# Sparse graph attention on one core: strided row tiles, inputs laid out turned, and a shorter slot schedule

**Profile.** One profiled execution on the slowest core, in us unless ns is written; L12 is line 12 of the kernel. 1 busy time (PEld: TensorE's weight loads), 2 busy tenths in 40 slices (PEclk: granted clock), 3 DMA queues, 4 the chain that ended last, 5 costly groups with the idle time before them and its releaser, 6 DMA issues.

```text
span 269.9 us, 4456 instructions
## 1 busy us (share of the span) xinstructions
PE 203.4 (75%) x1150; PEld 162.5 (60%) x1150; DVE 188.6 (70%) x857; ACT 171.6 (64%) x348; POOL 135.0 (50%) x164
## 2 busy tenths in 40 slices
PE   1899999767294647887988789697688787888470
PEld 1688888645273435775776668476467664666350
DVE  5377676465173575976887998798677888997661
ACT  2158876965545338749596896977587754464351
POOL 7812111100048628757686877873674077677000
PEclk9999999968668697999899999799959997999975
DMA  7999999999999999999999999999995033244112
GB/s 177 346 426 427 432 424 427 430 435 425 434 426 418 416 418 419 414 416 422 411 416 415 423 418 410 428 415 413 419 358 198 35 96 95 77 127 107 46 58 84
DMA packets 23547, 88.94 MB, mean 330 GB/s; under 512 B 7334, under 2 KB 15967, under 8 KB 19424
## 3 DMA queue, kind: packets, MB, share of 16 engines
q1 hardware_dynamic: 13648, 75.76, 68.1%
q0 software_dynamic: 5760, 12.86, 13.6%
q10 hardware_dynamic: 4112, 0.02, 0.9%
HBM read 84.26 MB, written 8.42 MB: 343 GB/s over the span
## 4 chain that ended last, share of the span: by engine, by line
DMA 34%; PE 26%; issue 13%; DVE 10%; POOL 8%; ACT 6%; POOLq 1%; SPq 0%; DVEq 0%; ACTq 0%
DMA adjb<-in_adj 16%; PE out_ps L455 9%; DMA G<-wh_rows,J 8%; POOL G L426 8%; DMA wh_rows<-Wh 7%; PE pack_ps L514 4%; ACT mask L600 4%; PE out_ps L494 3%; DMA X<-in_x 2%; PE a_ps L447 2%; PE info_bank L481 2%; PE out_ps L496 2%; PE out_ps L492 2%; DVE wsb L876 1%; PE a_ps L523 1%
## 5 line engine op out<-in xcount | busy, mean ns | idle before, releaser
L426 POOL DMA_INDIRECT G<-wh_rows,J x96 | 103.4, 1077 | 47.9 <-issue 22.8
L600 ACT ACTIVATE mask<-adjb,neg_half 128x1536 bf16<-128x1536 int32 x64 | 98.4, 1565 | 22.9 <-DMA adjb<-in_adj 17.0
L514 PE MATMUL pack_ps<-mask,bit_w 128*128 128x256 bf16 x512 | 72.6, 304 | 26.0 <-ACT mask L600 17.8
L514 PEld LDWEIGHTS pack_ps<-mask,bit_w 128*128 128x128 bf16 x512 | 54.0, 108 | 44.1 <-ACT mask L600 22.6
L876 DVE CUSTOM_DVE_ANT_0 wsb<-G,Wh 128x256 f32<-128x256 f32 x64 | 26.6, 418 | 22.0 <-DMA G<-wh_rows,J 21.8
L494 PE MATMUL out_ps<-G,dg 128*128 128x257 f32 x128 | 34.9, 398 | 0.0
L455 PE MATMUL out_ps<-WT,xT 128*128 128x256 f32 x128 | 34.0, 390 | 0.2
L494 PEld LDWEIGHTS out_ps<-G,dg 128*128 128x128 f32 x128 | 25.8, 202 | 4.1
L616 ACT ACTIVATE dg<-ident,wm 128x128 f32<-128x128 f32 x64 | 22.0, 391 | 8.0 <-DVE wm L900 4.2
L638 ACT ACTIVATE we<-sim 128x6 f32<-128x6 f32 x16 | 3.3, 206 | 36.5 <-DVE sim L895 36.5
L523 PE MATMUL a_ps<-Wh,R 128*128 128x256 f32 x64 | 21.2, 416 | 4.9 <-DVE dot L876 3.4
(11 more groups left out here) (115 smaller groups left out, 302.3 us busy)
## 6 DMA issues: line engine op xcount, KB each, us to landing
adjb<-in_adj SPq DMA_DIRECT2D x32, 2048.0 KB, 17.3
wh_rows<-Wh POOLq DMA_DIRECT2D x8, 516.0 KB, 16.8
X<-in_x SPq DMA_DIRECT2D x4, 1024.0 KB, 10.3
out<-X SPq DMA_DIRECT2D x32, 128.0 KB
G<-wh_rows,J POOLq DMA_INDIRECT x96, 7.3
wsb<-in_L_gnn_W SPq DMA_DIRECT2D x1, 256.0 KB, 3.1
adj_d<-in_adj ACTq DMA_DIRECT2D x1, 16.0 KB, 11.8
```

Of the source, the lines that this page charges most:

```text
L426: pool.indirect_dma_start(out=G[:, g, c, :], out_offset=None, in_=wh_rows, in_offset=bass.IndirectOffsetOnAxis(ap=J[:, t, c:c + 1].bitcast ...
L514: pe.matmul(pack_ps[t % 2][:, 0:WORDS], bit_w[:, q, :], mask[:, t % 2, q * WORDS:q * WORDS + WORDS], start=q == 0, stop=False)
L600: part = act.activation(mask[:, t % 2, lo:lo + QA // 2], adjb[:, t % NA, lo:lo + QA // 2], ACT.Sign, bias=neg_half[:, 0:1])
```

**Old kernel.**

- median of 3 runs: 270.99 us (270.9 to 271.35)
- the profiled execution: 271.63 us
- its span: 269.9 us
- busy: PE, DVE, ACT, POOL: 75%, 70%, 64%, 50%
- moved by DMA: 88.94 MB in 23547 packets, 15967 of them under 2 KB
- chain that ended last: DMA 34%, PE 26%, issue 13%, DVE 10%, POOL 8%, ACT 6%

**Task.**

```python
Wh = h @ W.T                                   # h is x
norms = jnp.linalg.norm(Wh, axis=1, keepdims=True)
sim = Wh @ Wh.T / (norms * norms.T + 1e-8)
mask = (adj > 0) | jnp.eye(N, dtype=bool)
alpha = jax.nn.softmax(jnp.where(mask, sim, -jnp.inf), axis=1)
x = _layernorm(x + alpha @ Wh)                 # eps 1e-5
```

**Modification.** Tile t now holds rows t, t + 32, t + 64, ... instead of 128 neighbouring rows, for `x`, `adj`, the output and the stored `Wh`. `X` and `W` are read from turned copies laid out before the launch, so that the projection reads `X` directly; `X` is made rows again afterwards, two tiles at a time, in slots 4 to 19. The projection takes slots 0 to 2. `Wh` is stored in four parts. A list takes two slots and the start of a third, the last four tiles make two batches of two, and `R` is made on VectorE without a matmul. The gather of tile t stands in slot t + 6, and there are 47 slots. VectorE's order inside a slot is new, and ScalarE compares before it spreads.

```diff
-BATCHES = [(t, 4) for t in range(0, 32, 4)]
-PROJ = [14, 6, 6, 6]
-LIST, RANK, SELECT = 2, 3, 4
-PRODUCT, DOT, MASK, SPREAD, SUM, MOMENTS, VAR, SHIFT, OUT = 1, 2, 3, 4, 5, 6, 7, 8, 9
-GATHERS = [t + 8 for t in range(32)]
+BATCHES = [(t, 4) for t in range(0, 28, 4)] + [(28, 2), (30, 2)]
+PROJ = [20, 6, 6]
+ROWS = 4
+AFTER = {"pack": 1, "find": 1, "gather": 6, "product": 7, "dot": 8, "exp": 8, "mask": 9, "spread": 10, "sum": 11,
+         "total": 11, "square": 12, "moments": 12, "var": 13, "shift": 14, "out": 15}
+LISTS = [
+    [[], ["p0"], ["r1", "mn"], ["p1", "sm"], ["r2", "d0", "p2", "d1"], ["r3", "lt"], ["ovr", "v16", "v32"], ["rank"], ["code", "ovk"], []],
+    [[], ["offc", "end"], ["ge"], ["ove", "R"], [], [], ["einf", "s1"], ["hit"], ["hk"], ["red", "sh", "i0"]],
+    [["li", "J"], [], [], [], [], [], [], [], [], []],
+]
...
-    x_t = x.rearrange("(t p) d -> p t d", p=P)
-    adj_t = adj.rearrange("(t p) j -> p t j", p=P)
-    wh_pairs = wh_rows.rearrange("(q p h) d -> p q h d", p=P, h=2)
+    x_t = x.rearrange("(p t) d -> p t d", p=P)
+    adj_t = adj.rearrange("(p t) j -> p t j", p=P)
+    wh_t = wh_rows.rearrange("(p t) d -> p t d", p=P)
...
-                sp.dma_start(X[:, q * XT:q * XT + XT, :], x_t[:, q * XT:q * XT + XT, :]).then_inc(x_loaded[q], 16)
+                sp.dma_start(X[:, q * XT:q * XT + XT, :], turned_x[:, q * XT:q * XT + XT, :]).then_inc(x_loaded[q], 16)
...
-                wait(pe, xT_ready, t + 1)
                 wait(pe, wh_kept, t - 1)
                 for k in range(K):
-                    last = pe.matmul(out_ps[t % 2][:, 0:D], xT[:, t % 2, k * P:k * P + P], WT[:, k, :],
+                    last = pe.matmul(out_ps[t % 2][:, 0:D], X[:, t, k * P:k * P + P], WT[:, k, :],
                                      start=k == 0, stop=k == K - 1)
...
+            def rowed(t):
+                wait(pe, x_kept, t // 2)
+                for j in range(2):
+                    for k in range(K):
+                        last = pe.transpose(x_ps[:, j * D + k * P:j * D + k * P + P], X[:, t + j, k * P:k * P + P], ident[:])
+                last.then_inc(x_rowed, 1)
...
                 if op == "R":
-                    wait(dve, row_done, b + 1)
...
-                    done(dve.tensor_scalar(R[:, b % 3, 0:nb, :].rearrange("p j e -> p (j e)"), row_ps[:, 0:nb * P],
-                                           row_no[:, 0:1], None, ALU.is_equal))
+                    for k in range(nb):
+                        last = dve.scalar_tensor_tensor(out=R[:, b % 3, k, :], in0=edge_no[:], scalar=own[:, k, I_OFF:I_OFF + 1],
+                                                        in1=GE[:, k, :], op0=ALU.is_ge, op1=ALU.subtract)
...
+                place(0)
+                for t in tiles(s, "find"):
+                    find(t, 0)
+                    find(t, 1)
+                place(1)
...
                 for t in pairs(s, "var"):
                     variance(t)
...
+                for t in tiles(s, "total"):
+                    moments(t, 0)
```

More of the change, by code:

```diff
@@ L39 @@
 GR = 8
-PACK, FIND = 1, 1
-BATCHES = [(t, 4) for t in range(0, 32, 4)]
-PROJ = [14, 6, 6, 6]
-LIST, RANK, SELECT = 2, 3, 4
-PRODUCT, DOT, MASK, SPREAD, SUM, MOMENTS, VAR, SHIFT, OUT = 1, 2, 3, 4, 5, 6, 7, 8, 9
-OC_V = 14
-GATHERS = [t + 8 for t in range(32)]
-LIST_OPS = ["p0", "r1", "mn", "p1", "sm", "r2", "d0", "p2", "d1", "r3", "lt", "ovr", "v16", "v32", "ovk",
-            "rank", "code", "offc", "end", "ge", "ove",
-            "R", "einf", "s1", "hit", "hk", "red", "sh", "i0", "li", "J"]
+BATCHES = [(t, 4) for t in range(0, 28, 4)] + [(28, 2), (30, 2)]
[3 more added lines that the diff above has]
+         "total": 11, "square": 12, "moments": 12, "var": 13, "shift": 14, "out": 15}
+OC_V = 14
+LISTS = [
[3 more added lines that the diff above has]
+]
+LIST_OPS = [op for part in LISTS for group in part for op in group]
 def wait(eng, s, v):
@@ L61, in wait, with gnn_layer @@
         eng.wait_ge(s, v)
-def gnn_layer(nc, x, adj, w, out):
+def gnn_layer(nc, x, turned_x, adj, turned_w, out):
     N, D = x.shape
@@ L69, in gnn_layer @@
     XT = T // XC
-    NC = 8
+    NC = 4
     CT = T // NC
@@ L73, in gnn_layer @@
     NB = len(BATCHES)
-    x_t = x.rearrange("(t p) d -> p t d", p=P)
-    adj_t = adj.rearrange("(t p) j -> p t j", p=P)
-    out_t = out.rearrange("(t p) d -> p t d", p=P)
-    w_h = w.rearrange("(h p) d -> p h d", p=P)
+    x_t = x.rearrange("(p t) d -> p t d", p=P)
+    adj_t = adj.rearrange("(p t) j -> p t j", p=P)
+    out_t = out.rearrange("(p t) d -> p t d", p=P)
     wh_rows = nc.dram_tensor("wh_rows", (N, ROW), F32, kind="Internal").ap()
-    wh_pairs = wh_rows.rearrange("(q p h) d -> p q h d", p=P, h=2)
+    wh_t = wh_rows.rearrange("(p t) d -> p t d", p=P)
     batch_of = {}
@@ L85, in gnn_layer, with batches @@
     last = [t0 + nb - 1 for t0, nb in BATCHES]
[L86 to L106, removed]
+    SLOTS = T + AFTER["out"]
     def tiles(s, stage):
-        return [t for t in range(T) if slot_of[stage][t] == s]
+        return [t for t in range(T) if t + AFTER[stage] == s]
     def pairs(s, stage):
-        return [t - 1 for t in range(1, T, 2) if slot_of[stage][t] == s]
+        return [t - 1 for t in range(1, T, 2) if t + AFTER[stage] == s]
+    def batches(s, slot):
+        return [b for b in range(NB) if last[b] + 1 + slot == s]
     def listed(b, op):
@@ L179, in gnn_layer @@
         G = sb("G", [P, GR, CH, ROW])
-        junk = wsb
+        junk = sb("junk", [P, 4, D])
         junk_a = sb("junk_a", [P, 2, D], BF16)
@@ L202, in gnn_layer @@
         info_bank = ps("info_bank", [P, 512])
-        row_ps = ps("row_ps", [P, 512])
+        x_ps = ps("x_ps", [P, 512])
         info_ps = info_bank[:, 0:NT * INFO].rearrange("p (j f) -> p j f", j=NT)
@@ L212, in gnn_layer @@
         x_loaded = [sem(f"x_loaded{q}") for q in range(XC)]
[L213 to L216, removed]
         wh_done = sem("wh_done")
+        x_rowed = sem("x_rowed")
+        x_kept = sem("x_kept")
         wh_kept = sem("wh_kept")
@@ L232, in gnn_layer @@
         off_done = sem("off_done")
-        row_done = sem("row_done")
         info_done = sem("info_done")
@@ L263, in gnn_layer @@
         adj_row = adjb[:, 0, :]
+        adj_cols = adj_row.rearrange("p (q t) -> p t q", t=T)
         norm_row = adjb[:, 1, :].bitcast(F32)
@@ L270, in gnn_layer @@
         sm = sb("sm", [P, 4])
-        u_d = [xT[:, k, :] for k in range(2)]
-        y_d, x_d = [wsb[:, k, :] for k in range(2)]
+        u_d = [junk[:, k, :] for k in range(2)]
+        y_d, x_d = [junk[:, 2 + k, :] for k in range(2)]
         turn_ps, nrow_ps = pack_ps
@@ L320, in projected, with turned @@
             return range(lo, lo + PROJ[s]) if s < len(PROJ) else range(0)
+        def turned(s):
+            return range(2 * (s - ROWS), 2 * (s - ROWS) + 1) if 0 <= s - ROWS < T // 2 else range(0)
         block = ctx.enter_context(nc.Block())
@@ L325, in _ @@
         def _(sp):
-            sp.dma_start(wsb[:], w_h).then_inc(w_loaded, 16)
+            sp.dma_start(WT[:], turned_w).then_inc(w_loaded, 16)
             for q in range(XC):
-                sp.dma_start(X[:, q * XT:q * XT + XT, :], x_t[:, q * XT:q * XT + XT, :]).then_inc(x_loaded[q], 16)
+                sp.dma_start(X[:, q * XT:q * XT + XT, :], turned_x[:, q * XT:q * XT + XT, :]).then_inc(x_loaded[q], 16)
             for i in range(NA):
@@ L372, in _ @@
                                pattern=[[1, P]], channel_multiplier=-1)
-            pool.iota(iota_i[:], pattern=[[1, 2], [2, P]], base=0, channel_multiplier=0).then_inc(pool_c, 1)
+            pool.iota(iota_i[:], pattern=[[1, WORDS]], base=0, channel_multiplier=0).then_inc(pool_c, 1)
             pool.wait_ge(pool_c, 3)
@@ L401, in _ @@
                 pool.wait_ge(norm_kept, c + 1)
-                pool.dma_start(wh_pairs[:, 2 * c:2 * c + 2, :, :],
-                               Wh[:, c * CT:c * CT + CT, :].rearrange("p (q h) d -> p q h d", h=2)).then_inc(rows_stored, 16)
+                pool.dma_start(wh_t[:, c * CT:c * CT + CT, :], Wh[:, c * CT:c * CT + CT, :]).then_inc(rows_stored, 16)
             for k in range(2):
@@ L407, in _, with norms @@
             pool.wait_ge(pool_c, 9)
+            def norms(b):
+                t0, nb = BATCHES[b]
+                wait(pool, info_done, b - 1)
+                pool.tensor_copy(info[:, b % 2, 0:nb, I_NORM], Wh[:, t0:t0 + nb, D + 1]).then_inc(norm_in, 1)
+            norms(0)
+            norms(1)
             pool.wait_ge(rows_stored, 16 * NC)
             for s in range(SLOTS):
[L411 to L414, removed]
                 for t in [t for t in tiles(s, "spread") if t < OC_V]:
@@ L421, in _ @@
                 for t in tiles(s, "gather"):
-                    g = t % GR
-                    wait(pool, list_s, listed(batch_of[t], "J"))
+                    b, g = batch_of[t], t % GR
+                    wait(pool, list_s, listed(b, "J"))
+                    if t == BATCHES[b][0] and b + 2 < NB:
```

(165 more changed lines are left out.)

7 lines of the change are left out of this document (removed).

**Predicted.** The prediction took the adj stream to bound the kernel until about 212 us, then a drain of 57.8 us. Its sum was 271.0 - 2 (stream) - 8 - 4 + 2 (drain) = 259 us, between 251 and 267 us.

**Effect.** Run time went down by 1.2%.

The changed kernel takes 267.72 us (median of 4 runs, 266.45 to 268.2) against 271.17 us for the kernel before beside it (270.9 to 272.23): a ratio of 0.988, with a 95% interval of 0.984 to 0.992. The change makes it 3.4 us faster; 12 us had been forecast. The profiled execution has a span of 265.6 us, where the kernel before had 269.9.

The account below looks back on a forecast made before the run.

Parts of the forecast that it names:

- X in 8 KB packets goes near 429 GB/s, some 5 us sooner: Stream's start: X's 4.2 MB, before at 246 GB/s in 1 KB packets, would go near 429 GB/s, about 5 us sooner.
- The last tile lands near 210 us: End of the adj stream: faster X against earlier gathers and stores, net near 210 us, where it was 212.1 us.
- 3 us on gathers and stores that move ahead of the stream's end: Stream: gathers and stores two slots earlier put more bytes before its end, about 3 us later, an estimate.
- The drain of 57.8 us gets 10 us shorter: Behind the last tile, from 212.1 to 269.9 us: 8 and 4 us saved, some 2 us given back.
- 8 for six gathers fewer behind the last list: Drain: six gathers instead of twelve stand behind the last list, 8 us less.
- 4 for a list a slot sooner: Drain: the last list is ready one slot sooner, some 4 us.
- 2 given back: Drain: VectorE must still walk five slots of 3.5 us between last list and last dots, some 2 us lost.
- Strided tiles may slow the saturated stream by 10%: Rival: tile rows 512 KB apart in DRAM cost the stream about 20 us, giving some 279 us; chance about one in twelve.

**Why the prediction was right and wrong.**

The forecast was 259 us, 12 us less than before; measured were 267.72 us, 3.4 us less. The main cause is a load that the forecast never mentioned. The diagonal of adj, 4096 packets of 4 bytes, used to slip in between the 1 KB packets of X and landed at 11.8 us. With X in 8 KB packets it had far fewer turns, for each queue passes one packet in its turn (551 small ones beside 551 large ones from 4 to 14 us). It landed at 60.1 us, VectorE stood 18.8 us for it in slot 3 (the program is written in slots, each comparing one tile of adj), no buffer of adj was freed, and the DMA engines ran at 296 and 150 GB/s from 54 to 66 us. With those 4096 packets made 128 by reading other entries of adj into the same tile, and everything else as changed, the kernel took 259.76 us: some 8 us of the forecast gain had gone there (8.0 by the medians, 6.8 with each run against the kernel before measured beside it).

Point by point:

- "X in 8 KB packets goes near 429 GB/s, some 5 us sooner": right as a rate, too high in size. In the run without the wait for the diagonal 427 GB/s were moved from 6 to 12 us, and 9.0 MB in the first 24 us for 8.1 MB before, which is 2.2 us at 429 GB/s (an estimate from these two counts). With X back in 1 KB packets the kernel took 263.77 us, 4.0 us more than without the wait, but there X went slower than it had before (7.5 MB in 24 us). What the step left out is what the 1 KB packets of X had let through. They were in the profile: the page before lists 4112 packets of 0.02 MB on a queue of their own, and a load of 16 KB that took 11.8 us.
- "The last tile lands near 210 us": this is the step that failed, for it had no term for the load of the diagonal. The last tile landed at 221.2 us by ScalarE's last comparison, because VectorE stood still for the diagonal and the stream ran dry behind it. Without that wait it landed at 211.9 us, 1.9 us from the forecast and 0.2 us from the 212.1 us of before: the 2.2 us that X won were lost again elsewhere. The forecast had put 3 us on gathers and stores that move ahead of the stream's end; they and the rest had moved 84.6 MB by then for 84.3, which is 0.9 us, and what took the remainder is open.
- "The drain of 57.8 us gets 10 us shorter (8 for six gathers fewer behind the last list, 4 for a list a slot sooner, 2 given back)": right in the sum, wrong in the parts. It went to 44.4 us, 13.3 shorter, and to 45.6 us, 12.2 shorter, in the run without the wait for the diagonal. GpSimd's last 24 gathers divide these 12.2 us. Before, they began at 216.1 us, 4.0 us behind the last tile; in that run at 207.7 us, 4.3 us ahead of it: 8.3 us. They took 1.6 us less from first to last, and what follows them 2.3 us less. The forecast read GpSimd's 11.9 us of waiting for lists as time behind the last rank at 224.7 us, but 10.2 of them ended at 216.1 us, before the 24 gathers, and only 1.7 stood before the last twelve. So an earlier start was the large part, and six gathers fewer behind the last list had little to win against the kernel before. In the new schedule the small batches do count: with the last four tiles in one batch of four GpSimd waited 7.5 us for the last list, and the kernel took 5.8 us more (273.24 against 267.42 us, in two kernels alike but for that).
- That 259.76 us, without the wait, lies so near the forecast 259 is in part luck: the stream gave 0.2 us where 2 had been forecast, and the drain 12.2 us where it was 10.
- "Strided tiles may slow the saturated stream by 10%": they did not. Ahead of the gathers, from 24 to 54 us, all traffic ran at 426 GB/s with strided tiles and at 425 with contiguous ones. Beside the gathers, from 100 to 190 us, it ran at 407 GB/s in the changed kernel for 417 before, but at 415 and 414 in the two runs of strided tiles in which nothing waited for the diagonal, less than 1% under the contiguous ones.

The two rivals to the cause were tried. The diagonal's own addresses, which the change spreads 512 KB apart, are not what holds it up: read in the old order, in one run, it landed at 60.4 us. And it is no matter of what else was changed: the kernel before with nothing but 8 KB packets of X had the diagonal at 65.1 us, VectorE waiting 13.0 us, and took 274.7 us against 269.97. Nor did it help to want the diagonal later, as far as this was tried. With the two operations that need it moved from slot 3 to slot 9 the landing moved too, from 60.1 to 93.5 us, the wait was 18.7 us again, and the time 267.42 us. The load finished once the large packets ran out, and it was the wait itself that made them run out.

**What to carry to other kernels.**

When a large load is made coarser, list every small-packet load that is in flight beside it, with the first instruction that needs it. Its bytes say nothing of its time; its packets do, for each queue passes one packet in its turn. Count the small packets, and divide by the turns per us that the neighbours give: 3180 were left in the changed kernel at 4 us, and the stream then gave 19 to 55 turns per us. Make such a load of fewer, longer packets, as was tried here (3.6 us for the same 16 KB), or have it over before a stream of large packets begins, which was not tried by itself. Moving its consumer later moves the hole, unless it moves beyond the time that the packets need. And when a stream is saturated, ask what could stop the engine that frees its buffers, for one wait of 18.8 us cost some 8 us here in spite of four buffers.

**What the runs showed of the hardware.**

The DMA engines share their time between queues by packets and not by bytes, one packet of each queue that has work. In the changed kernel 551 packets of 4 bytes passed beside 551 of about 8 KB from 4 to 14 us, and 233 beside 233 rows of adj and 233 rows of Wh from 22 to 34 us; with the diagonal needed later, 1805 beside 1806 from 14 to 90 us. In the kernel before 2526 passed beside 2588 of about 1 KB from 4 to 12 us. The Trainium skill says in "DMA: Bandwidth & Descriptors", section "Queues, rings and completion order", that an engine goes round its queues a packet at a time; the traces agree, with these equal counts. A packet here is what the profile counts as one; whether it is the page's no run shows.

Tiles of 128 rows of 16 KB that lie 512 KB apart in DRAM were read as fast as contiguous ones: 426 GB/s in all from 24 to 54 us for 425 before, and 432 for 429 in the last 6 us of these. The table in "Latency and other measured facts" of the same page of the Trainium skill has this pitch at nearly the full rate for copies within DRAM, and loss only at wider ones; for reads into the core the trace agrees, and wider ones weren't run.

TensorE came out of the hole at the lower of its two clocks: the granted clock was 0.50 (1.2 GHz) from 48 to 66 us and 0.55 from 66 to 72, after TensorE had stood idle since about 43 us. The packing of one tile took 3.57 us at 62 us, for 1.92 us at 218 us, where the clock was 1.00 (2.4 GHz).
